# A decoder layer on one core: three reorderings in the delta-rule stage

## The chip, the cores and the metric

The kernel runs on one core of one Trainium2 chip. The metric is the device time of one execution, in microseconds. Engines are named TensorE (PE in the rows), VectorE (DVE), ScalarE (ACT), GpSimd (POOL) and SyncE (SP, which only issues DMAs). Each engine runs its own instructions strictly in the order in which they are written; between engines only semaphores order the work.

## The reference

A decoder layer with batch B = 4, T = 512 tokens and D = 512: a gated delta-rule attention with H = 16 heads (key width 96, value width 192), a small cross attention to sets, and a feed-forward layer with weights rounded to three values. The change lies in the first part:

```python
q = _causal_conv_silu(hidden_states @ Wq, conv_q)      # 4 taps along time, then silu
k = _causal_conv_silu(hidden_states @ Wk, conv_k)
v = _causal_conv_silu(hidden_states @ Wv, conv_v)
q = _l2norm(q) * DK ** (-0.5)
k = _l2norm(k)
beta = jax.nn.sigmoid(hidden_states @ Wb) * 2.0
g = -jnp.exp(A_log) * jax.nn.softplus(hidden_states @ Wa + dt_bias)

def step(S, inp):
    q_t, k_t, v_t, g_t, b_t = inp
    S = S * jnp.exp(g_t)[..., None, None]
    kv = jnp.einsum('bhk,bhkv->bhv', k_t, S)
    delta = (v_t - kv) * b_t[..., None]
    S = S + jnp.einsum('bhk,bhv->bhkv', k_t, delta)
    o = jnp.einsum('bhk,bhkv->bhv', q_t, S)
    return (S, o)
...
o = o * jax.lax.rsqrt(var + EPS) * norm_weight * jax.nn.silu(gate)
return o.reshape(B, T, VAL_DIM) @ Wo
```

## The kernel before

The kernel has four stages, one after the other: layer norm and scalars, the delta rule, the cross attention, the feed-forward layer. The delta rule takes most of the time. It is worked in 64 steps, one for each head and each chunk of 128 tokens (16 heads x 4 chunks, c = 0 to 3), all four batches at once, with a pipeline around it (steps -2 to 64). The program is written out in full; there is no loop on the chip. In step n the engines work on three chunks at a time:

- "project": the projection and convolution for chunk n + 2. Three groups j = 0, 1, 2 of 128 channels (keys with part of v, queries with part of v, the rest of v). For each, TensorE makes the product (L697, 12 matmuls with 512 columns) in a PSUM bank, ScalarE applies the first tap (`tap0`, L956), VectorE the other three (`conv`, L1163, for all but the first chunk of a head with the correction for the chunk's edge, L1169), ScalarE takes the tanh (`tanh`, L963) and copies the last three tokens to `tail` (L965), and VectorE makes silu from it (`silu`, L1184). On GpSimd `carry` (L616 to L621) makes the corrections from `tail`.
- "turn": for chunk n + 1 the transposes to token order (L717), the key products (`keys`, L735), the sums of exponents (L725, from the matrix `Gm` that GpSimd's `exponents` makes at L606), the norms of the keys (`keyscale`, L1203 to L1213, with the small `nsse` at L1208), the masked matrix LT, and the inverse of its 16x16 blocks: LT goes to DRAM and back, VectorE runs 13 small pieces (`rec(0)` to `rec(12)`, L1234 to L1259), and the blocks go through DRAM to `X` and `XT`.
- "recur": for chunk n the inverse is built up from the blocks (L763 to L800, `Y16` by VectorE at L1194), the state is read and updated (L826), and the gates are made (L814).
- "output": for chunk n - 1 `gated` (L1325) scales the output, `high` and `low` split it in two halves of 16 bits, TensorE turns it (L839) and multiplies by Wo (L857, four results in banks 4, 7, 6 and 5), and VectorE adds each to x (`add_x`, L1339).

Three orders matter here. On TensorE, within a step: the first projection, the keys, the inverse with pieces of the second projection between, then the third projection, the four output products, the gates of the first pair, `XT @ V` of the first pair (L826), gates, `XT @ V` of the second pair, and the end of the recurrence. The first `XT @ V` goes to bank 6 and waits for the third `add_x`, which reads that bank; the second goes to bank 5 and waits for the fourth. On ScalarE and VectorE the order is a tuple of (condition, function) that is walked through in each step; the change edits both tuples. On GpSimd it is the body of `step`. A wait stands in the function that issues the instruction: `past(a, "proj_done", q + 1)` in `tap0` holds ScalarE until TensorE has ended that projection.

Of the kernel before, what the change touches and what calls it, by code (L numbers as in the profile page):

```python
# [38 lines left out]
TERN = N_J // 2 + 1  # L39
# [320 lines left out]
def stage_delta_rule(nc, io, keep):  # L360

    x_sb, hhi, hlo, sc, dec, cst, bank, gam, tern_in, tern_out, smv = (keep[k] for k in ("x", "hhi", "hlo", "sc", "dec", "cst", "bank", "gam", "tern", "tern_out", "smv"))
    with ExitStack() as ctx:
# [218 lines left out]
        def _(pool):  # L582
# [20 lines left out]
            def exponents(n):  # L603

                past(pool, "dif_done", n)
                nc.gpsimd.tensor_tensor(Gm[:, :, :], over(U, 1, B),  # L606
                                        over(sc[:, G_, ds(n, 1), :].squeeze(1), 2, P), ALU.mult).then_inc(s["Gm_ready"], 1)
# [37 lines left out]
            def step(st):  # L645
                n, m, c = st.n, st.n + 1, st.c
                if st.output:
# [7 lines left out]
                    nc.gpsimd.tensor_tensor(rn[:, :], ms[:, :], mhalf[:, :], ALU.pow).then_inc(s["r_ready"], 1)  # L655
                if st.project:
                    if st.cp:
                        carry(st)
                    if not st.recur:
                        exponents(n + 2)  # L660
                if st.turn:
                    key_decay(m, st.pm)
                if st.recur:

                    past(pool, "su_done", 2 * n)
                    for i in range(B):
                        nc.gpsimd.tensor_scalar(K2[:, i, :], tok[st.p][:, i, K_AT:K_AT + DK], Em[st.p][:, i, P - 1:P], None,  # L667
                                                ALU.mult).then_inc(s["K2_ready"], 1)
                    if st.project:
                        exponents(n + 2)  # L670
                if st.turn:
# [278 lines left out]
        def _(a):  # L950
# [8 lines left out]
            def tanh(st, j):  # L959
                q, t = 3 * (st.n + 2) + j, ORDER[j]  # L960
                past(a, "conv_done", 4 * q + 4)
                past(a, "silu_done", q)
                nc.scalar.activation(th[:, :, :], y[(st.p + j) % 2][:, :, :], ACT.Tanh).then_inc(s["tanh_done"], 1)  # L963
                past(a, "corr_ready", 5 * carried(st.n + 2))
                nc.scalar.activation(tail[st.p][:, t, :, :], bank[(st.p + j) % 2][:, :].rearrange("p (b t) -> p b t", b=B)[:, :, P - 3:],  # L965
                                     ACT.Copy).then_inc(s["tail_done"], 1)

            def high_a(h, q):
# [38 lines left out]
            def step(st):  # L1007
# [101 lines left out]
                def jobs(place):  # L1109
                    for i in done_jobs(st, place):  # L1110
                        ternary(i)
# [10 lines left out]
                for go, what in ((T_, decay), (P_, lambda: tap0(st, 0)), (True, lambda: heads(0)), (T_, lambda: jobs(0)), (R_, copy_x32), (T_, lambda: tokens(st, 0)),  # L1122
                                 (R_, copy_y32), (P_, lambda: tanh(st, 0)), (R_, copy_x64), (T_, lambda: tokens(st, 1)), (O_, high), (P_, lambda: tap0(st, 1)),
                                 (R_, copy_yj), (R_, lambda: read_qs(0)), (T_, lambda: tokens(st, 2)), (R_, join), (R_, lambda: read_qs(1)),
                                 (T_, lambda: tokens(st, 3)), (O_, lambda: read_onT(0)), (O_, lambda: read_onT(1)),
                                 (P_, lambda: tanh(st, 1)), (P_, lambda: tap0(st, 2)), (True, lambda: heads(1)), (T_, lambda: jobs(1)), (T_, norms), (R_, lambda: gate_tanh(0)),
                                 (R_, lambda: read_d(0)), (R_, lambda: read_d(1)), (T_, turn_block), (P_, lambda: tanh(st, 2)),
# [9 lines left out]
        def _(v):  # L1137
# [49 lines left out]
            def step(st):  # L1187
# [182 lines left out]
                for go, what in ((T_, keyscale), (T_, masked), (R_, y16), (P_, lambda: conv(st, 0, 1)), (P_, lambda: conv(st, 0, 2)), (R_, products), (P_, lambda: conv(st, 0, 3)),  # L1370
                                 (R_, lambda: w_pair(0)), (R_, lambda: w_pair(1)), (n == TERN - 1, magnitudes), (True, lambda: lows(0)), (O_, gated), rec(0), rec(1),
                                 rec(2), rec(3), (P_, lambda: silu(st, 0)), (O_, low), (P_, lambda: conv(st, 1, 1)), (P_, lambda: conv(st, 1, 2)), rec(4),
                                 (P_, lambda: conv(st, 1, 3)), rec(5), rec(6), (True, lambda: lows(1)), (P_, lambda: silu(st, 1)), rec(7),
# [614 lines left out]
```

## Time and profile before

| | us |
|---|---|
| median of 3 runs (lowest, highest) | 2555.63 (2555.32, 2555.82) |
| the profiled execution | 2555.63 |
| its span | 2553.8 |
| TensorE busy | 2384.6 (93% of the span) |
| VectorE busy | 2097.8 (82%) |
| ScalarE busy | 1423.2 (56%) |
| GpSimd busy | 880.4 (34%) |

The span is the time between the first and the last instruction of the profiled execution. Busy times say how much work an engine has, not what sets the end: that is read from the timeline, where a row gives the start, the time taken and, in brackets, how long the engine sat idle before it and what ended that. The windows table gives for a stretch the busy time of each engine and the clock that was granted to TensorE, as a share of the full clock. The delta-rule stage lies from about 75 to about 2230 us of the span.

### The profile page before, as it was taken

What the parts mean: (1) busy time and instruction counts of PE and PEld (TensorE: products, weight loads), DVE (VectorE), ACT (ScalarE), POOL (GpSimd) and SP (SyncE); (2) the same over time, 40 slices, a digit from 0 to 9 for tenths busy, and PEclk for the clock granted to TensorE, in tenths of its full rate; (3) what the DMA queues carried; (4) which work ended last, traced back from release to release, by engine and by line L of the source; (5) the groups of instructions that cost most, each with busy time, mean ns of one, the idle gap of its engine ahead of it and who ended that gap; (6) DMA issues with size and microseconds to landing.
All of it is one profiled execution on the core that took longest, in us unless ns stands there. A gap on an engine that the chain in (4) does not pass through costs nothing. (4 is left out here: it accounts for less than half of the span.)

```text
span 2553.8 us, 55368 instructions
## 1 busy us (share of the span) xinstructions
PE 2384.6 (93%) x19896; PEld 1654.4 (65%) x19896; DVE 2097.8 (82%) x4621; ACT 1423.2 (56%) x3875; POOL 880.4 (34%) x1391
## 2 busy tenths in 40 slices
PE   3599999999999999999999999999999999787998
PEld 3267676767676767676767676767676767553443
DVE  6578888888888888988888988888888888466776
ACT  2356565656656556665666666665555554314554
POOL 0223333333333333332333333333333332115554
PEclk8789999999999999998999998999999999778999
DMA  2211121122212212221222222221111010030000
GB/s 92 64 38 51 49 51 50 52 50 52 50 52 50 52 44 60 58 56 42 51 60 55 58 57 59 58 60 35 35 34 35 21 35 21 6 129 5 22 17 26
DMA packets 289342, 120.76 MB, mean 47 GB/s; under 512 B 211462, under 2 KB 267046, under 8 KB 288556
## 3 DMA queue, kind: packets, MB, share of 16 engines
q1 hardware_dynamic: 289068, 117.21, 17.6%
q8 instruction: 159, 2.61, 0.4%
q14 instruction: 115, 0.94, 0.1%
HBM read 85.42 MB, written 31.74 MB: 46 GB/s over the span
## 5 line engine op out<-in xcount | busy, mean ns | idle before, releaser
L1163 DVE SCALAR_TENSOR_TENSOR d_y<-bank,d_cw,d_y 128x508 f32<-128x508 f32 (+2 forms) x576 | 422.4, 733 | 21.4 <-ACT d_y L956 8.9
L642 POOL TENSOR_TENSOR d_V<-d_tok,d_kinv 128x640 f32<-128x640 f32 (+1 forms) x128 | 130.0, 1036 | 454.4 <-issue 437.6
L650 POOL TENSOR_SCALAR d_ms<-d_sso 128x4 f32<-128x4 f32 x64 | 14.5, 227 | 670.2 <-ACT d_junk L1094 670.2
L1339 DVE SCALAR_TENSOR_TENSOR x<-bank,x 128x512 f32<-128x512 f32 x256 | 173.5, 678 | 47.4 <-PE bank L857 47.4
L956 ACT ACTIVATE d_y<-bank,d_cw 128x512 f32<-128x512 f32 x192 | 131.5, 685 | 107.4 <-PE bank L697 107.2
L1079 ACT ACTIVATE d_thg<-bank 128x384 f32<-128x384 f32 x128 | 62.2, 486 | 223.7 <-PE bank L814 223.7
L667 POOL TENSOR_SCALAR d_K<-d_tok,d_Em 128x96 f32<-128x96 f32 x256 | 145.1, 582 | 0.1
L1005 ACT ACTIVATE d_tok<-bank 128x384 f32<-128x384 f32 x256 | 125.5, 490 | 31.5 <-PE bank L717 27.5
L963 ACT ACTIVATE d_th<-d_y 128x512 f32<-128x512 f32 x192 | 121.6, 633 | 27.3 <-DVE d_y L1169 16.0
L1184 DVE SCALAR_TENSOR_TENSOR d_yv<-d_th,d_y 128x512 f32<-128x512 f32 x128 | 90.0, 703 | 55.5 <-ACT d_th L963 47.8
L857 PE MATMUL bank<-d_wo1h,d_onT 128*128 128x512 f16 x384 | 128.4, 389 | 4.0 <-ACT d_onT L1106 4.0
L1325 DVE SCALAR_TENSOR_TENSOR d_on<-d_O,d_rn,d_gate 128x192 f32<-128x192 f32 x256 | 128.4, 559 | 1.5 <-POOL d_rn L655 1.5
L814 PE MATMUL bank<-d_wgh,hhi 128*128 128x192 f16 x1024 | 126.3, 246 | 0.0
L814 PE MATMUL bank<-d_wgl,hhi 128*128 128x192 f16 x1024 | 126.3, 246 | 0.0
L814 PE MATMUL bank<-d_wgh,hlo 128*128 128x192 f16 x1024 | 126.3, 246 | 0.0
L697 PE MATMUL bank<-hhi,d_wa0h 128*128 128x512 f16 x384 | 107.7, 391 | 18.3 <-DVE d_wa0l L1140 15.7
L857 PE MATMUL bank<-d_wo0h,d_onT 128*128 128x512 f16 x384 | 124.7, 379 | 0.0
L1094 ACT ACTIVATE d_junk<-d_O 128x192 f32<-128x192 f32 x256 | 89.6, 351 | 54.0 <-DVE d_O L1286 40.3
L1694 POOL TENSOR_TENSOR f_zv<-f_zv,f_zg 128x512 f32<-128x512 f32 x64 | 86.8, 1356 | 88.3 <-DVE f_zv L1860 56.9
L1084 ACT ACTIVATE d_Dl<-bank 128x384 f32<-128x384 f32 x128 | 62.8, 491 | 89.7 <-PE bank L826 89.7
L697 PE MATMUL bank<-hhi,d_wa0l 128*128 128x512 f16 x384 | 108.6, 394 | 0.0
L826 PE MATMUL bank<-d_V,d_XT 128*128 128x192 f32 x512 | 108.5, 335 | 0.0
(288 smaller groups left out, 6944.2 us busy)
## 6 DMA issues: line engine op xcount, KB each, us to landing
lt_blocks<-d_LT SPq DMA_DIRECT2D x64, 256.0 KB, 2.9
d_fw<-turned_gate_w SPq DMA_DIRECT2D x32, 256.0 KB, 3.0
d_XT<-x_blocks SPq DMA_DIRECT2D x128, 64.0 KB, 2.4
d_X<-x_blocks SPq DMA_DIRECT2D x128, 64.0 KB, 2.4
d_fw<-turned_val_w SPq DMA_DIRECT2D x32, 256.0 KB, 3.0
d_fw<-turned_out_w SPq DMA_DIRECT2D x32, 256.0 KB, 2.9
d_st<-in_L_attn_Wg_dram SPq DMA_DIRECT2D x16, 384.0 KB, 4.1
ternary<-d_ft SPq DMA_DIRECT2D x48, 128.0 KB, 2.1
```

The lines of the kernel that those rows point to most:

```text
L642: last = nc.gpsimd.tensor_tensor(V[q][:, :, lo:hi], tok[q][:, :, at:at + hi - lo], over(kinv[:, :], 2, hi - lo), ALU.mult)
L667: nc.gpsimd.tensor_scalar(K2[:, i, :], tok[st.p][:, i, K_AT:K_AT + DK], Em[st.p][:, i, P - 1:P], None, ALU.mult).then_inc(s["K2_ready"], 1)
L697: last = nc.tensor.matmul(acc[:, :], wa[st.wp][w][:, k, t * P:(t + 1) * P], x[:, k, :].rearrange("p (b t) -> p b t", b=B)[:, :, st.cp * P: ...
L814: last = nc.tensor.matmul(bank[(4, 7)[pair]][:, i * DV:(i + 1) * DV], x[:, k, tile * P:(tile + 1) * P], wg[w][:, k, :], start=(e == 0), st ...
L826: last = nc.tensor.matmul(bank[at][0:rows, i * DV:(i + 1) * DV], lhsT(e), rhs(e), start=True, stop=True)
L857: last = nc.tensor.matmul(bank[(4, 7, 6, 5)[i]][:, :], o, w, start=(e == 0), stop=(e == len(terms) - 1))
L956: nc.scalar.activation(y[(st.p + j) % 2][:, :, :].rearrange("p b t -> p (b t)"), bank[(st.p + j) % 2][:, :], ACT.Copy, scale=cw[:, ds(st.k ...
L963: nc.scalar.activation(th[:, :, :], y[(st.p + j) % 2][:, :, :], ACT.Tanh).then_inc(s["tanh_done"], 1)
L1005: nc.scalar.activation(tok[st.pm][:, i, :], bank[2][:, 0:QKV], ACT.Copy).then_inc(s["tok_read"], 1)
L1163: nc.vector.scalar_tensor_tensor(out=yy[:, :, tap:], in0=pp[:, :, 0:P - tap], scalar=cw[:, ds(st.kp, 1), t, 3 - tap], in1=yy[:, :, tap:], ...
L1325: nc.vector.scalar_tensor_tensor(out=on[:, i, :], in0=O[:, i, :], scalar=rn[:, i:i + 1], in1=gate[:, i, :], op0=ALU.mult, op1=ALU.mult).th ...
L1339: nc.vector.scalar_tensor_tensor(out=xs, in0=bank[(4, 7, 6, 5)[i]][:, :], scalar=1.0 / (SO * SW), in1=xs, op0=ALU.mult, op1=ALU.add).then_ ...
```

## The change

Four instructions or functions change place; none is added and none removed. GpSimd makes `Gm` for chunk n + 2 ahead of the corrections of `carry` and of the key decay, where it stood behind the four `K2` instructions. ScalarE copies `tail` before it takes the tanh, for each of the three groups. ScalarE applies the first tap of group 2 ahead of the tanh of group 1. VectorE makes the silu of group 0 ahead of `gated` and of the first four pieces of the recursion, where it stood behind them.

```diff
--- GpSimd, step
                 if st.project:
+                    exponents(n + 2)
                     if st.cp:
                         carry(st)
-                    if not st.recur:
-                        exponents(n + 2)
...
                                                 ALU.mult).then_inc(s["K2_ready"], 1)
-                    if st.project:
-                        exponents(n + 2)
--- ScalarE, tanh
                 past(a, "conv_done", 4 * q + 4)
-                past(a, "silu_done", q)
-                nc.scalar.activation(th[:, :, :], y[(st.p + j) % 2][:, :, :], ACT.Tanh).then_inc(s["tanh_done"], 1)
                 past(a, "corr_ready", 5 * carried(st.n + 2))
                 nc.scalar.activation(tail[st.p][:, t, :, :], bank[(st.p + j) % 2][:, :].rearrange("p (b t) -> p b t", b=B)[:, :, P - 3:],
                                      ACT.Copy).then_inc(s["tail_done"], 1)
+                past(a, "silu_done", q)
+                nc.scalar.activation(th[:, :, :], y[(st.p + j) % 2][:, :, :], ACT.Tanh).then_inc(s["tanh_done"], 1)
--- ScalarE, the tuple
-                                 (P_, lambda: tanh(st, 1)), (P_, lambda: tap0(st, 2)), (True, lambda: heads(1)), ...
+                                 (P_, lambda: tap0(st, 2)), (P_, lambda: tanh(st, 1)), (True, lambda: heads(1)), ...
--- VectorE, the tuple
-                                 ..., (True, lambda: lows(0)), (O_, gated), rec(0), rec(1),
-                                 rec(2), rec(3), (P_, lambda: silu(st, 0)), (O_, low), ...
+                                 ..., (True, lambda: lows(0)), (P_, lambda: silu(st, 0)), (O_, gated), rec(0), rec(1),
+                                 rec(2), rec(3), (O_, low), ...
```

In the order of the instructions, ScalarE in the later half of an ordinary step, from the copy of the turned output (`d_onT`) to the read of the first gates (`d_thg`). Before:

```order
L1106 ACTIVATE d_onT<-bank 128x512
L963 ACTIVATE d_th<-d_y 128x512
L965 ACTIVATE d_tail<-bank 128x12
L956 ACTIVATE d_y<-bank,d_cw 128x512
L989 ACTIVATE d_fw,d_fsum<-d_fw 128x512
L1057 ACTIVATE d_sq,d_ss<-d_tok 128x96 x4
L1079 ACTIVATE d_thg<-bank 128x384
```

After (the line numbers are those of the changed file, 2 or 3 lower):

```order
L1103 ACTIVATE d_onT<-bank 128x512
L953 ACTIVATE d_y<-bank,d_cw 128x512
L960 ACTIVATE d_tail<-bank 128x12
L963 ACTIVATE d_th<-d_y 128x512
L986 ACTIVATE d_fw,d_fsum<-d_fw 128x512
L1054 ACTIVATE d_sq,d_ss<-d_tok 128x96 x4
L1076 ACTIVATE d_thg<-bank 128x384
```

The first tap `d_y` of group 2, which waits for the third projection, went ahead of the tanh `d_th` of group 1, and the tail ahead of the tanh.

VectorE in the first half of the same step, from the update of V (`d_V`) to the low half of the output (`d_ohl`); `d_on` is `gated`, `d_yv` is silu(0), the instructions on `d_XTb` are the first four pieces of the recursion. Before:

```order
L1269 SCALAR_TENSOR_TENSOR d_V<-bank,sc,d_V 128x192 x4
L1325 SCALAR_TENSOR_TENSOR d_on<-d_O,d_rn,d_gate 128x192 x4
L1234 COPY d_XTb<-d_Lb 32x8
L1240 TENSOR_TENSOR d_XTb<-d_Lb,d_XTb 32x4x2x2
L1242 TENSOR_TENSOR d_XTb<-d_XTb,d_Lb 32x4x2
L1244 TENSOR_TENSOR d_part<-d_XTb 32x8
L1184 SCALAR_TENSOR_TENSOR d_yv<-d_th,d_y 128x512
L1333 TENSOR_TENSOR d_ohl<-d_on,d_ohl 128x4x128
```

After:

```order
L1266 SCALAR_TENSOR_TENSOR d_V<-bank,sc,d_V 128x192 x4
L1181 SCALAR_TENSOR_TENSOR d_yv<-d_th,d_y 128x512
L1322 SCALAR_TENSOR_TENSOR d_on<-d_O,d_rn,d_gate 128x192 x4
L1231 COPY d_XTb<-d_Lb 32x8
L1237 TENSOR_TENSOR d_XTb<-d_Lb,d_XTb 32x4x2x2
L1239 TENSOR_TENSOR d_XTb<-d_XTb,d_Lb 32x4x2
L1241 TENSOR_TENSOR d_part<-d_XTb 32x8
L1330 TENSOR_TENSOR d_ohl<-d_on,d_ohl 128x4x128
```

silu(0) went ahead of five groups. Later in the step, silu(1), the rest of the recursion, the adds to x and silu(2) keep their order.

GpSimd at the start of a step, from the output's scale (`d_rn`) to the key decay (`d_UB`). Before:

```order
L655 TENSOR_TENSOR d_rn<-d_ms,d_mhalf 128x4
L616 TENSOR_TENSOR d_corr<-d_tail,d_cw 128x36
L619 TENSOR_TENSOR d_share<-d_tail,d_cw 128x12x2
L621 TENSOR_TENSOR d_corr<-d_corr,d_share 128x12x2
L619 TENSOR_TENSOR d_share<-d_tail,d_cw 128x12
L621 TENSOR_TENSOR d_corr<-d_corr,d_share 128x12
L627 TENSOR_TENSOR d_UB<-cst,d_Dn 128x512
```

After:

```order
L655 TENSOR_TENSOR d_rn<-d_ms,d_mhalf 128x4
L606 TENSOR_TENSOR d_Gm<-cst,sc 128x512
L616 TENSOR_TENSOR d_corr<-d_tail,d_cw 128x36
L619 TENSOR_TENSOR d_share<-d_tail,d_cw 128x12x2
L621 TENSOR_TENSOR d_corr<-d_corr,d_share 128x12x2
L619 TENSOR_TENSOR d_share<-d_tail,d_cw 128x12
L621 TENSOR_TENSOR d_corr<-d_corr,d_share 128x12
L627 TENSOR_TENSOR d_UB<-cst,d_Dn 128x512
```

`Gm` now stands between the two, and no longer behind `K2` (L667) further on.

## Rows read from the trace of the kernel before

**Rows 1.** Windows table: busy us per engine, granted clock; steps 27, 28 and 32.

```profile
1008.27:1040.65 32.38, 32.38 (x288) 23.14 (x287) 27.29 (x62) 21.03 (x58) 10.98 (x20) 1.00 0.28 73
1040.65:1072.09 31.44, 29.64 (x272) 21.01 (x271) 29.23 (x64) 20.55 (x59) 12.92 (x20) 1.00 0.19 47
1170.07:1207.58 37.51, 35.47 (x271) 24.36 (x270) 29.73 (x63) 20.59 (x58) 12.59 (x20) 0.82 0.15 39
```

**Rows 2.** Timeline (start, us, engine, line, what): TensorE in step 27.

```profile
1033.92 0.49 PE L814 MATMUL bank<-d_wgh,hlo 128*128 128x192 f16 x4
1034.25 0.84 PE L826 MATMUL bank<-d_V,d_XT 128*128 128x192 f32 x4
```

**Rows 3.** Timeline, VectorE, step 27.

```profile
1017.28 2.24 DVE L1325 SCALAR_TENSOR_TENSOR d_on<-d_O,d_rn,d_gate 128x192 f32<-128x192 f32 x4
...
1027.69 0.69 DVE L1184 SCALAR_TENSOR_TENSOR d_qT<-d_th,d_y 128x512 f32<-128x512 f32 x1 [1.41 <-ACT d_th L963]
...
1029.23 0.69 DVE L1339 SCALAR_TENSOR_TENSOR x<-bank,x 128x512 f32<-128x512 f32 x1 [0.51 <-PE bank L857]
...
1030.31 0.69 DVE L1339 SCALAR_TENSOR_TENSOR x<-bank,x 128x512 f32<-128x512 f32 x1 [0.21 <-PE bank L857]
...
1033.12 0.67 DVE L1339 SCALAR_TENSOR_TENSOR x<-bank,x 128x512 f32<-128x512 f32 x1
```

**Rows 4.** Timeline, ScalarE, step 27.

```profile
1027.00 0.66 ACT L963 ACTIVATE d_th<-d_y 128x512 f32<-128x512 f32 x1
...
1028.22 0.69 ACT L956 ACTIVATE d_y<-bank,d_cw 128x512 f32<-128x512 f32 x1 [0.49 <-PE bank L697]
1028.80 1.32 ACT L983 ACTIVATE d_wo1h<-d_st,d_nw 128x512 f16<-128x512 f32 x2
...
1038.51 0.16 ACT L965 ACTIVATE d_tail<-bank 128x12 f32<-128x12 f32 x1
1038.57 0.48 ACT L1079 ACTIVATE d_thg<-bank 128x384 f32<-128x384 f32 x1
```

**Rows 5.** Timeline, step 28: ScalarE, VectorE, then TensorE.

```profile
1059.00 0.69 ACT L956 ACTIVATE d_y<-bank,d_cw 128x512 f32<-128x512 f32 x1 [0.69 <-PE bank L697]
...
1059.70 0.67 DVE L1184 SCALAR_TENSOR_TENSOR d_qT<-d_th,d_y 128x512 f32<-128x512 f32 x1
...
1064.23 0.67 DVE L1339 SCALAR_TENSOR_TENSOR x<-bank,x 128x512 f32<-128x512 f32 x1
...
1064.70 0.49 PE L814 MATMUL bank<-d_wgh,hlo 128*128 128x192 f16 x4
1065.18 0.89 PE L826 MATMUL bank<-d_V,d_XT 128*128 128x192 f32 x4
```

**Rows 6.** Timeline around Gm and nsse: step -1, then step 28.

```profile
102.40 1.04 POOL L606 TENSOR_TENSOR d_Gm<-cst,sc 128x512 f32<-128x512 f32 x1
...
102.47 0.98 DVE L1208 SCALAR_TENSOR_TENSOR d_nsse<-d_nrec,d_mone 128x4 f32<-128x4 f32 x1
...
1043.08 0.25 POOL L616 TENSOR_TENSOR d_corr<-d_tail,d_cw 128x36 f32<-128x36 f32 x1
...
1043.19 0.16 DVE L1208 SCALAR_TENSOR_TENSOR d_nsse<-d_nrec,d_mone 128x4 f32<-128x4 f32 x1
...
1044.84 0.47 DVE L1194 SCALAR_TENSOR_TENSOR d_Y<-bank,cst 128x64 f32<-128x64 f32 x2
...
1046.12 0.31 PE L770 MATMUL bank<-d_Y,d_XT 64*64 64x32 f32 x4
...
1049.19 1.46 DVE L1325 SCALAR_TENSOR_TENSOR d_on<-d_O,d_rn,d_gate 128x192 f32<-128x192 f32 x4
```

**Rows 7.** Timeline, step -1 and the wait that follows it.

```profile
113.77 0.69 DVE L1184 SCALAR_TENSOR_TENSOR d_qT<-d_th,d_y 128x512 f32<-128x512 f32 x1
...
114.66 0.69 ACT L956 ACTIVATE d_y<-bank,d_cw 128x512 f32<-128x512 f32 x1 [0.85 <-PE bank L697]
...
126.08 1.07 PE L763 MATMUL bank<-d_X,d_LT 64*64 64x32 f32 x16 [7.18 <-DMA d_X<-x_blocks]
```

More of the change, by code:

```diff
@@ L1125, in step @@
                                  (T_, lambda: tokens(st, 3)), (O_, lambda: read_onT(0)), (O_, lambda: read_onT(1)),
-                                 (P_, lambda: tanh(st, 1)), (P_, lambda: tap0(st, 2)), (True, lambda: heads(1)), (T_, lambda: jobs(1)), (T_, norms), (R_, lambda: gate_tanh(0)),
+                                 (P_, lambda: tap0(st, 2)), (P_, lambda: tanh(st, 1)), (True, lambda: heads(1)), (T_, lambda: jobs(1)), (T_, norms), (R_, lambda: gate_tanh(0)),
                                  (R_, lambda: read_d(0)), (R_, lambda: read_d(1)), (T_, turn_block), (P_, lambda: tanh(st, 2)),
@@ L1370, in step @@
                 for go, what in ((T_, keyscale), (T_, masked), (R_, y16), (P_, lambda: conv(st, 0, 1)), (P_, lambda: conv(st, 0, 2)), (R_, products), (P_, lambda: conv(st, 0, 3)),
-                                 (R_, lambda: w_pair(0)), (R_, lambda: w_pair(1)), (n == TERN - 1, magnitudes), (True, lambda: lows(0)), (O_, gated), rec(0), rec(1),
-                                 rec(2), rec(3), (P_, lambda: silu(st, 0)), (O_, low), (P_, lambda: conv(st, 1, 1)), (P_, lambda: conv(st, 1, 2)), rec(4),
+                                 (R_, lambda: w_pair(0)), (R_, lambda: w_pair(1)), (n == TERN - 1, magnitudes), (True, lambda: lows(0)), (P_, lambda: silu(st, 0)), (O_, gated), rec(0), rec(1),
+                                 rec(2), rec(3), (O_, low), (P_, lambda: conv(st, 1, 1)), (P_, lambda: conv(st, 1, 2)), rec(4),
                                  (P_, lambda: conv(st, 1, 3)), rec(5), rec(6), (True, lambda: lows(1)), (P_, lambda: silu(st, 1)), rec(7),
```

## The prediction

> **What bounds the kernel now.** I read the windows table first, then the timeline of each engine over one step. In the delta-rule stage (steps 0 to 63, from 120 to about 2200 us) an ordinary step is bound by TensorE without a gap: from one key product to the next it is busy for 32.38 of 32.38 us, beside 27.29 us on VectorE [rows 1]. The first step of a head (c = 0) is 31.44 us long and has 31.44 - 29.64 = 1.80 us without matmuls. So the reader should ask of every moved instruction whether it reaches a matmul later, or sooner in the few places where TensorE waits.
>
> The place to look at is the end of the output projection. Step 27, the last of a head: TensorE's pair `XT @ V` of batches 0 and 1 (L826) starts at 1034.25, 0.33 after the matmul group before it (1033.92), as groups of that size follow one another, so unheld [rows 2]. That pair waits for the third `add_x` (x_added), which VectorE ran from 1033.12 for 0.67, to 1033.79 [rows 3]. The cover is 0.46 us. Before its four adds VectorE waited three times: 1.41 for the tanh of the second projection (silu 1), then 0.51 and 0.21 for TensorE's output matmuls [rows 3].
>
> **The change part by part.**
>
> *tap0(2) ahead of tanh(1) on ScalarE.* This is the large one. tanh(1) ran at 1027.00 and released silu(1) at 1027.69, 0.69 later; tap0(2) came after and had to wait for the third projection until 1028.22 [rows 3, 4]. Now tanh(1) stands behind that wait. From the rows: tap0(2) at 1028.22, the next instruction 0.58 later (1028.80), the tail copy, which is now first, another 0.06 (1038.51 to 1038.57), then 0.69 from tanh to silu: 1028.22 + 0.58 + 0.06 + 0.69 = 1029.55 [rows 4]. silu(1) starts 1.86 late. VectorE is in order, so recursion pieces 7 to 12, all four adds and the third convolution queue behind it. The two waits of 0.51 + 0.21 = 0.72 vanish, since the matmul results are there by then; 1.14 is left. The third add ends at 1033.79 + 1.14 = 1034.93, 0.68 after the pair wanted to start.
>
> To this comes the release. In step 28 (c = 0) the pair already starts late, 0.48 after the group before it (1064.70) instead of 0.33. The third add there runs from 1064.23 for 0.67, ends at 1064.90, and the pair starts at 1065.18, 0.28 after it [rows 5]. I bound the release by 0 and 0.28 and take 0.28, the only row in which this wait seems to bind. So the pair starts at 1035.21 instead of 1034.25: 0.96 us of new TensorE idle. The fourth add ends at its old time + 1.14 and the second pair stands behind the first and moves by 0.96, so its add needs only 0.18 of cover: no second stall. Nothing recovers this in the next step, because silu(1) is again tied to the end of TensorE's own third projection. Every ordinary step pays anew. Steps that both project and output are 1 to 61: 46 ordinary ones and 15 with c = 0. 46 x 0.96 = 44.2 us.
>
> With c = 0 VectorE comes late to silu(1) anyway, at 1059.70. The new time is 1059.00 + 0.58 + 0.06 + 0.69 = 1060.33, a shift of 0.63 without a wait to absorb it, and the pair is already at its limit: 15 x 0.63 = 9.5 us [rows 5]. ScalarE itself arrives later at its norms by 0.64, which its wait for the gates hides.
>
> *Tail copy ahead of tanh.* 0.06 later for tanh(0) and tanh(2), a tail released 0.5 earlier. TensorE's waits for the tail are only in the prologue. The 0.06 is in the sums above and below; else nothing.
>
> *silu(0) ahead of gated and the first four recursion pieces.* VectorE now waits for tanh(0) before gated. Gated took 2.24 for its four instructions in step 27 beside GpSimd's Gm, and 1.46 in step 28 without it [rows 3, 6]; it starts later now and runs alone, so it ends at most about a microsecond later. What hides all of it is the wait for silu(1), 1.41 before and 1.41 + 1.86 = 3.27 now [rows 3]. If that cover were gone it would cost up to 1 us a step. I cost it at nothing. The other side, a gain of VectorE time, is hidden by the same wait.
>
> *exponents (Gm) ahead of carry.* Gm goes from the end of GpSimd's burst to its start, right onto VectorE's key scale. Its own wait, for the exponent sums of the same step (L725), is over about then. In the prologue this has happened once: Gm from 102.40 for 1.04 us, and the 128x4 `nsse` (two SBUF inputs) from 102.47 took 0.98, against 0.16 in step 28 [rows 6]. It ended with Gm. Now in step 28: GpSimd would start Gm where carry starts, at 1043.08, moved by what VectorE's late output step adds relative to TensorE: 1.14 + 0.06 - 0.96 = 0.24. Gm ends at 1043.32 + 1.04 = 1044.36, nsse ends there instead of 1043.19 + 0.16 = 1043.35: 1.01 later. Y16 (L1194) ends at 1044.84 + 0.47 + 1.01 = 1046.32 and TensorE wanted it at 1046.12 (L770) [rows 6]. 0.20 of stall, x 15 = 3.0 us. In the ordinary step TensorE has no gap at all in this passage, while step 28 has 1.80 [rows 1], so I take 0 there; with the same 0.20 it would be 46 x 0.20 = 9 more. Below: 0, if the two do not collide. The Trainium skill, SBUF — State Buffer, "Who interferes with whom", says that a VectorE instruction with two SBUF inputs is blocked completely by a GpSimd instruction that reads SBUF and was issued first. By that rule the stall is the one worked out; if the port were shared in proportion it would be below 0.2. The row of 0.98 agrees with the rule. The corrections for the convolution and the key decay move 1.04 later on GpSimd; their takers (convolution 0's last add, next step's products, K2 at the step's end) come microseconds later.
>
> *Prologue.* Step -1 is bound by latency: silu(1) at 113.77, then VectorE back to back to the blocks, whose landing TensorE awaits for 7.18 us at 126.08. With tap0(2) at 114.66, silu(1) becomes 114.66 + 0.58 + 0.06 + 0.69 = 115.99: 2.2 us later, and all of it is on the path [rows 7].
>
> **Sum.** 44.2 + 9.5 + 3.0 + 2.2 = 58.9 us. The profiled execution took 2555.63 us (span 2553.8 and 1.8 around it), which is the median of the three runs. 2555.6 + 58.9 = 2614.5; I say 2614.
>
> **The rivals.**
>
> *The pair is released at once* (release 0 instead of 0.28). Ordinary steps pay 0.68, 31.3 us; with c = 0 the old 0.28 of lateness is then of another source and cover, 0.63 - 0.28 = 0.35, 5.3 us. With 3.0 + 2.2: 2597. For it: in an ordinary step the pair is unheld and no row shows what a release costs. Against: in step 28 the pair is late just behind the add [rows 5].
>
> *The clock falls more often.* In step 32, where TensorE waited for the blocks, the granted clock over the step is 0.82 (a mean between the two levels, 1.2 and 2.4 GHz) and the step takes 37.51 instead of 31.44, so 6.07 more; step 28 with 1.80 of idle stayed at 1.00 [rows 1]. The change adds idle time in these steps. If all 15 fell, of which two did already: 13 x 6.07 = 79, giving 2693; if a third more fell, 2640. Against: the new idle of 0.2 at Y16 is small and the 0.63 stands far from the others. The Trainium skill, TensorE: Matmul & The Clock Gate, "HAM oscillation — how this bites in real kernels", tells of a kernel that drops to the low clock anew in each tile because each has a wait; by it the same waits in each head could do so each time. Step 28's row says that idle of this size need not.
>
> *No change.* The 1.86 would be swallowed: VectorE's waits (0.72) and the cover (0.46) hold 1.18. It needs tap0(2) to be released 0.9 us earlier than its row. Nothing shows that. 2556.
>
> *Faster.* Gm no longer collides with gated. Gated took 2.24 us in step 27, 0.78 over the 1.46 that it takes alone. If VectorE set the pace between gated and the adds, 46 x 0.78 = 36 us would come off: 2520. It decides if VectorE has no wait in between, and the trace has one of 1.41 us [rows 3], besides a TensorE that is busy all the step [rows 1].
>
> **How the numbers follow.** Forecast 0.60 (its own range 2604 to 2626), instant release 0.18, clock 0.09, no change 0.07, faster 0.06. For this kernel about 0.2% (5 us) can be told from no change. Slower by over that: 0.87; same 0.07; faster 0.06. The range of 2592 to 2640 takes in the instant release with its Gm term at 0, and some more falls of the clock.
>
> **What would show it.** In the changed profile: silu(1)'s wait for tanh grows from 1.41 to about 3.3 us in an ordinary step; the pair `XT @ V` starts 0.7 to 1.0 us after the matmul group before it, not 0.33; step 27 takes 33.3 us instead of 32.4 from one key product to the next; nsse takes 0.5 to 1 us in every step; gated shrinks to about 1.46; and TensorE waits for Y16 in c = 0 steps alone. The forecast is wrong if the pair is unheld, if another matmul is held more than this one, or if the granted clock of the stage goes well below its present level.

## The result and the profile after

The changed kernel takes 2596.55 us (median of 4 runs, 2590.6 to 2602.45), the kernel before 2555.48 us beside it (4 runs, 2547.44 to 2555.82). The ratio is 1.0169 with a 95% interval of 1.0138 to 1.02. So the change costs 41 us. The profiled execution took 2598.32 us, with a span of 2596.2.

First the head of the profile's page, which says little: VectorE has 40 us less to do than before (2097.8), TensorE nearly the same amount, and the mean clock is 0.970 (0.964 before).

```profile
span 2596.2 us, 55340 instructions
...
PE 2380.0 (92%) x19873; PEld 1648.9 (64%) x19896; DVE 2057.7 (79%) x4621; ACT 1422.1 (55%) x3875; POOL 882.2 (34%) x1391
...
PEclk9789999999999999999999999999999999788999
```

Then the waits (engine, line, what it waited for: us in total, times, longest). A line number is two or three lower than before: L823 is the `XT @ V` pair (L826 before), L1181 silu, L1336 `add_x`.

```profile
DVE d_qT L1181 <- ACT d_th L963: 156.7, 63, 3.9
...
PE bank L823 <- DVE x L1336: 35.4, 61, 0.9
```

The first is silu(1) waiting for tanh(1): 62.5 us in 45 waits before. The second did not exist before: TensorE now waits for the third `add_x` in each of the 61 steps that project and output.

The windows table of steps 27 and 28 answers to [rows 1]: 33.16 us instead of 32.38, 32.04 instead of 31.44, both at full clock (here and below a step runs from one key product to the next; the step 28 of [rows 1] ends 0.03 behind that, so its step is 31.41). The third row is step 32, which fell to the low clock for a part of its time in the profile before (37.51 us, clock 0.82) and doesn't here.

```profile
1032.05:1065.21 33.16, 32.58 (x287) 23.15 (x286) 26.42 (x63) 21.00 (x57) 10.94 (x20) 1.00 0.27 71
1065.21:1097.25 32.04, 29.63 (x271) 20.99 (x270) 29.31 (x64) 20.47 (x58) 12.46 (x20) 1.00 0.19 46
...
1197.61:1229.51 31.90, 29.63 (x272) 20.98 (x270) 29.29 (x64) 20.57 (x58) 12.90 (x20) 1.00 0.17 46
```

The timeline of step 27 shows where the 0.78 comes from. ScalarE, answering to [rows 4]: tap0(2) now comes first, then the tail, then tanh(1).

```profile
1052.00 0.69 ACT L953 ACTIVATE d_y<-bank,d_cw 128x512 f32<-128x512 f32 x1 [1.08 <-PE bank L694]
1052.58 0.17 ACT L960 ACTIVATE d_tail<-bank 128x12 f32<-128x12 f32 x1
1052.64 0.63 ACT L963 ACTIVATE d_th<-d_y 128x512 f32<-128x512 f32 x1
```

VectorE, answering to [rows 3]. silu(1) waits 3.73 us instead of 1.41 and starts 21.25 us into the step instead of 19.42. None of the four adds has a wait of its own left.

```profile
1053.30 0.69 DVE L1181 SCALAR_TENSOR_TENSOR d_qT<-d_th,d_y 128x512 f32<-128x512 f32 x1 [3.73 <-ACT d_th L963]
...
1054.27 0.67 DVE L1336 SCALAR_TENSOR_TENSOR x<-bank,x 128x512 f32<-128x512 f32 x1
...
1055.07 0.67 DVE L1336 SCALAR_TENSOR_TENSOR x<-bank,x 128x512 f32<-128x512 f32 x1
...
1057.85 0.67 DVE L1336 SCALAR_TENSOR_TENSOR x<-bank,x 128x512 f32<-128x512 f32 x1
...
1059.44 0.67 DVE L1336 SCALAR_TENSOR_TENSOR x<-bank,x 128x512 f32<-128x512 f32 x1
```

TensorE, answering to [rows 2]. The third add ends at 1057.85 + 0.67 = 1058.52 and the pair starts 0.25 later. It starts 1.07 us behind the group before it, where it was 0.33 [rows 2].

```profile
1057.70 0.49 PE L811 MATMUL bank<-d_wgh,hlo 128*128 128x192 f16 x4
1058.77 0.89 PE L823 MATMUL bank<-d_V,d_XT 128*128 128x192 f32 x4 [0.58 <-DVE x L1336]
```

Laid side by side step for step, the two profiled executions differ like this (a windows table by key products, summed):

| | before | after | difference |
|---|---|---|---|
| 46 ordinary steps | 1506.2 | 1546.4 | +40.2, of which 46 x 0.78 = 35.9 |
| 15 steps with c = 0 | 489.5 | 487.8 | -1.7: 15 x 0.63 = +9.5, and -11.2 elsewhere |
| steps -1 and 0 | 59.8 | 61.9 | +2.1 |
| ahead of and behind these | 498.3 | 500.1 | +1.8 |

The -11.2 is nearly all from steps 32 and 44. In the profile before the granted clock fell to 0.82 over them and they took 37.51 and 37.17 us; here both are at 1.00 and take 31.90 and 33.21. Of the +40.2, the 4.3 over 35.9 are mostly waits for landed blocks (L763 before, L760 after): 3.3 us in 8 ordinary steps before, 6.1 in 13 after. Such waits and low-clock steps vary from one execution to the next: the runs of one kernel lie up to 32 us apart (2542.67 to 2574.49 for the tail copy alone).

### The profile page after: what moved, and what is told of

Read it like the earlier page. It is cut to its first block and busy times, and to the rows that moved or that the text cites. A ratio compares the mean times of both kernels' runs of the same rounds, so it can differ in the third digit from the quotient of the medians.

```text
span 2596.2 us, 55340 instructions
## 1 busy us (share of the span) xinstructions
PE 2380.0 (92%) x19873; PEld 1648.9 (64%) x19896; DVE 2057.7 (79%) x4621; ACT 1422.1 (55%) x3875; POOL 882.2 (34%) x1391
## 5 line engine op out<-in xcount | busy, mean ns | idle before, releaser
L642 POOL TENSOR_TENSOR d_V<-d_tok,d_kinv 128x640 f32<-128x640 f32 (+1 forms) x128 | 123.7, 987 | 446.9 <-issue 428.7
L1336 DVE SCALAR_TENSOR_TENSOR x<-bank,x 128x512 f32<-128x512 f32 x256 | 171.9, 671 | 22.3 <-PE bank L854 22.3
L1181 DVE SCALAR_TENSOR_TENSOR d_yv<-d_th,d_y 128x512 f32<-128x512 f32 x128 | 88.9, 695 | 110.1 <-ACT d_th L963 110.1
L1181 DVE SCALAR_TENSOR_TENSOR d_qT<-d_th,d_y 128x512 f32<-128x512 f32 x64 | 44.3, 691 | 156.7 <-ACT d_th L963 156.7
L823 PE MATMUL bank<-d_V,d_XT 128*128 128x192 f32 x512 | 110.7, 339 | 35.4 <-DVE x L1336 35.4
L672 POOL TENSOR_SCALAR d_epsq<-d_ss 128x4 f32<-128x4 f32 x64 | 31.0, 484 | 251.8 <-ACT d_sq L1054 251.8
```

The source lines that it names most:

```text
L642: last = nc.gpsimd.tensor_tensor(V[q][:, :, lo:hi], tok[q][:, :, at:at + hi - lo], over(kinv[:, :], 2, hi - lo), ALU.mult)
L823: last = nc.tensor.matmul(bank[at][0:rows, i * DV:(i + 1) * DV], lhsT(e), rhs(e), start=True, stop=True)
L1181: nc.vector.scalar_tensor_tensor(out=dst, in0=th[:, :, :], scalar=1.0, in1=y[(st.p + j) % 2][:, :, :], op0=ALU.add, op1=ALU.mult).then_inc ...
L1336: nc.vector.scalar_tensor_tensor(out=xs, in0=bank[(4, 7, 6, 5)[i]][:, :], scalar=1.0 / (SO * SW), in1=xs, op0=ALU.mult, op1=ALU.add).then_ ...
```

## The experiments

Theory A, the prediction's: the swap on ScalarE makes silu(1) late, TensorE then waits for the third `add_x`, and that is the whole loss. Rivals, with the letters of the expectations below: B, the early silu(0) does it, by making VectorE late; C, Gm at the head of GpSimd's burst does it, by holding up the key scale. The first five runs take the change apart. The kernel before measured 2557.92 us beside the first four (25 runs, 2546.93 to 2573.92).

### The swap alone

```diff
-  (P_, lambda: tanh(st, 1)), (P_, lambda: tap0(st, 2)),
+  (P_, lambda: tap0(st, 2)), (P_, lambda: tanh(st, 1)),
```

> The kernel before, with the first tap of group 2 ahead of the tanh of group 1 on ScalarE and nothing else. Theory A (the swap alone holds the first XT @ V through the late third add): TensorE is held there 61 times for 0.57 us each, an ordinary step grows by 0.75 to 0.80 us and a first step of a head by 0.6, and the time is 40 to 50 us above before, as with the whole change. Theory B (silu(0) ahead of gated and the blocks is what makes VectorE late): no hold at XT @ V, the time within 5 us of before. Theory C (Gm upon the key scale): the same as B, within 5 us.

Measured: 2596.01 us (4 runs), ratio 1.0148 (1.0112 to 1.0184). The waits of this kernel:

```profile
DVE d_qT L1184 <- ACT d_th L963: 155.2, 64, 3.8
...
PE bank L826 <- DVE x L1339: 30.8, 61, 0.5
```

Both waits are there, and the time is that of the whole change. This fits A, and neither B nor C, which had the time within 5 us of before. The wait ahead of the pair is 0.50 us a step, 0.07 less than with the tail copy ahead of tanh as well (35.4 / 61 = 0.58): the 0.06 that the prediction gave to the tail copy.

### Everything but the swap

Against the changed kernel:

```diff
-  (P_, lambda: tap0(st, 2)), (P_, lambda: tanh(st, 1)),
+  (P_, lambda: tanh(st, 1)), (P_, lambda: tap0(st, 2)),
```

> The whole change without the swap of tap and tanh: Gm early, tail first, silu(0) early. Theory A: no hold at XT @ V; what VectorE saves at gated and loses at the key scale is swallowed by its wait for the tanh of group 1; within 5 us of before, perhaps 0 to 2 us less by the prologue, where silu(0) no longer waits behind the blocks. Theory B or C: most of the 41 us is here. A third theory, that the early Gm costs TensorE at Y16 in the first step of each head: up to 3 us more, with TensorE idle before L770.

Measured: 2560.8 us (10 runs), ratio 1.0022 (0.9988 to 1.0055). TensorE has no wait for an add, and neither B nor C with 41 us is there. Its runs reach up to 2582.3, so a few us of loss can't be excluded by it. The third theory holds in small: in the c = 0 steps Gm starts some 0.04 ahead of `nsse`, which takes 1.00 to 1.03 us, and in the steps without another delay TensorE starts on Y16 0.05 after its end, at 5.55 to 5.58 us of the step. Such a step takes 31.48 instead of 31.4, so this is about 1 us in all.

### Gm alone at the head of the burst

The last line removed stands behind K2:

```diff
   if st.project:
+      exponents(n + 2)
       if st.cp: carry(st)
-      if not st.recur: exponents(n + 2)
...
-      if st.project: exponents(n + 2)
```

> The kernel before, with Gm ahead of the corrections on GpSimd and nothing else. Theory A: a 128x4 instruction of the key scale takes 0.5 to 1 us instead of 0.16 in every step, gated falls from 2.2 to 1.4 us, both are swallowed, time within 5 us of before. Theory C: slower by 20 to 40 us with TensorE held before L770 or L763.

Measured: 2557.15 us (10 runs), ratio 1.0002 (0.9982 to 1.0021). The group of `nsse` in the table of instruction groups (line, engine, operation, times | busy, mean ns | idle before):

```profile
L1205 DVE SCALAR_TENSOR_TENSOR d_nsse<-d_nrec,d_mone 128x4 f32<-128x4 f32 x64 | 41.0, 640 | 2.2
```

Its mean is 640 ns, against 184 in the swap alone, where Gm stands at its old place. So Gm does hold VectorE up, as predicted, and it costs nothing by itself that the time shows: C falls.

### silu(0) early, and the tail copy early

```diff
-  (O_, gated), rec(0), rec(1), rec(2), rec(3), (P_, lambda: silu(st, 0)), (O_, low),
+  (P_, lambda: silu(st, 0)), (O_, gated), rec(0), rec(1), rec(2), rec(3), (O_, low),
```

> The kernel before, with silu(0) ahead of gated and of the first four pieces of the recursion and nothing else. Theory A: VectorE waits 1 us for the tanh of group 0; gated ends later by 0.6 us or so, since Gm is over when it starts, and the high half on ScalarE may start up to 0.5 us late, with a little more idle at L800 in the first step of a head; within 5 us of before. Theory B: slower by 20 to 40 us, with a hold of TensorE in ordinary steps.

Measured: 2562.71 us (10 runs), ratio 1.0018 (0.9993 to 1.0043), no wait ahead of the pair, so B falls. Its waits show a smaller cost that was expected, of TensorE at L800 in c = 0 steps. Before, then here:

```profile
PE bank L800 <- ACT d_YJ L1045: 4.2, 14, 0.3
...
PE bank L800 <- ACT d_YJ L1045: 9.3, 11, 1.0
```

Ten of the c = 0 steps wait 0.79 to 0.98 us there instead of 0.33, and an undisturbed one takes 31.95 to 32.04 instead of 31.4. In the whole change, and without the swap, that wait is 0.33 again.

The tail copy alone is ScalarE's `tail` ahead of `th` in `tanh(st, j)`, as in the change; the kernel before measured 2557.85 us beside it (21 runs).

> The kernel before with one part of the change alone: on ScalarE the copy of the tail stands ahead of tanh, so tanh(j) comes one small copy (0.17 us by its row, 0.06 late in the forecast as the copy overlaps) later and the tail 0.5 us earlier. Forecast: silu(1) waits 0.1 us longer, 1.5 instead of 1.4 us, and everything behind it is hidden by the 0.46 us of cover ahead of the third add_x: no difference, 2550 to 2562. The rival (the 0.06 shows in c = 0 steps, where the cover is gone, 15 x 0.06 = 1 us) can't be told apart by the time; a result over 2566 would say that ScalarE is nearer to the path than I take it to be.

Measured: 2562.15 us (10 runs), ratio 1.0013 (0.9988 to 1.0039). Neither silu(0) nor the tail copy is told from nothing by the time.

### The changed kernel with the adds moved away from the wait

If A is the whole story, the loss must go when the third add comes earlier on VectorE, the swap kept.

```diff
-  rec(9), (P_, lambda: conv(st, 2, 1)), rec(10), (O_, lambda: add_x(2)), rec(11), (O_, lambda: add_x(3)),
+  rec(9), (O_, lambda: add_x(2)), (O_, lambda: add_x(3)), (P_, lambda: conv(st, 2, 1)), rec(10), rec(11),
```

> This is the changed kernel (2596.6 us) with one thing moved on VectorE: the third and fourth add_x stand right behind rec(9), ahead of conv(2,1) and rec(10); the swap on ScalarE stays. The theory (A: the swap makes silu(1) about 1.9 us late, and the whole loss comes from the third add_x, for which the first pair of XT @ V waits): silu(1) stays late, waiting some 3.7 us for tanh(1), but the third add comes some 1.5 us earlier than in the changed kernel, so the idle time of TensorE ahead of XT @ V (35.4 us in 61 waits) goes to below 3 us, the ordinary step back to about 32.4 us, and the time to 2550 to 2562. The rival (B: a late silu(1) costs through whatever stands behind it on VectorE, the third tap and its convolution too): conv(2,1) and silu(2) are now later still, a new hold stands at the next step's products or at the tail, and the time stays at 2585 or above.

Measured: 2597.8 us (4 runs), ratio 1.0165 (1.0137 to 1.0193). The wait ahead of the pair is gone, and not one microsecond was won. My expectation was wrong, and the rival's number, 2585 or above, came. The waits tell where the loss stands now (L767 is the product that reads Y16):

```profile
PEld bank L767 <- DVE d_Y L1191: 53.0, 61, 1.4
...
PE bank L767 <- DVE d_Y L1191: 23.6, 46, 1.2
```

In this kernel VectorE has one wait left from silu(1) at 21.68 us of the step, the 0.77 of silu(2) for tanh(2), and none from there to Y16 of the next step. It comes to the key scale late, and then `nsse` takes 0.77 under Gm. Y16 ends 6.06 us into the step, where TensorE wants it at 5.68. So a late silu(1) has two takers, one behind the other. The wait for the first had covered the second.

The second taker has most of the loss, not all of it. At the full clock the four steps of a head (c = 0, 1, 2, 3) take 31.65 + 33.44 + 33.35 + 33.35 = 131.8 us here and 31.97 + 33.59 + 33.60 + 33.16 = 132.3 in the changed kernel, 8 us less over the 15 heads. The granted clock took these back: six of the 15 c = 0 steps are below the full clock in this profile (the row is the windows table of the first, at 0.90), and one in that of the changed kernel; the mean clock is 0.961 or 0.962 in all four runs here, and 0.967 to 0.970 in the five executions of the changed kernel.

```profile
521.67:556.29 34.62, 32.80 (x271) 22.41 (x271) 29.36 (x62) 18.70 (x56) 12.15 (x20) 0.90 0.14 35
```

### The same with Gm at its old place, and with Gm alone beside it

The swap and the early adds, the rest as before:

> The swap alone (2596.0 us), with the third and fourth add_x right behind rec(9) on VectorE; Gm, silu(0) and the tail copy stay as in the kernel before. The same move made in the changed kernel took the wait ahead of XT @ V away and gained nothing: there VectorE worked without a gap from silu(1) to Y16 of the next step, and TensorE waited at the product that reads Y16 (53 us in 61 waits). If VectorE's whole run from silu(1) to the next Y16 is the second limit (theory A2: a late silu(1) has two takers, the third add and, behind it, the next step's Y16), then Gm counts here, since nsse under Gm takes 0.77 instead of 0.16 in this run of instructions: without Gm at the head of GpSimd's burst Y16 comes 0.6 earlier in the ordinary steps, the wait at Y16 is 0.1 to 0.3 us a step instead of about 0.87, and the time is 2563 to 2580. If instead the conv(2,1) that now comes later sets the end (theory A3, over silu(2) and the tail), Gm does not matter and the time is 2590 to 2600.

Measured: 2562.44 us (10 runs; before 2557.24 in 17), ratio 1.0026 (0.9998 to 1.0055). Theory A2 had 2563 to 2580, A3 2590 to 2600, so A3 falls. The swap is in, silu(1) waits as long as ever, and against the kernel before the loss is gone but for 5 us, which the interval does not quite tell from nothing:

```profile
DVE d_qT L1184 <- ACT d_th L963: 152.4, 63, 3.8
...
PEld bank L770 <- DVE d_Y L1194: 23.7, 50, 1.1
```

The waits have no row of TensorE held by an add; of its matmuls with Y16 (the row shown is of their weight loads, which run ahead) there is 1.1 us in 2 waits. The step with c = 3 takes 0.40 more (step 27 takes 32.78 instead of 32.38): the key product at its end is held for the read of the output (`d_O`) behind silu(2), which starts 1.12 later (31.48 instead of 30.36 into the step).

```profile
1045.83 0.91 PE L735 MATMUL bank<-d_yv 96*128 96x128 f32 x6 [0.24 <-DVE d_O L1286]
```

But the step with c = 0 behind it gives this back, 30.93 instead of 31.4, so that a head at the full clock takes 129.4 us, as before. The 5 us are not in these steps; in this profile six c = 0 steps are below the full clock, and three in the profile before.

Now the one part put back, Gm at the head:

> The swap and the early adds (2562.4 us) with Gm (exponents) moved to the head of GpSimd's burst, and nothing else. Alone, Gm at the head cost nothing (2557.2). If a late silu(1) makes VectorE's run of instructions to the next Y16 the limit (A2), the 0.6 us by which nsse grows under Gm now comes whole on TensorE in the ordinary steps: 46 x 0.6 = 28 us and a little, 2588 to 2598, with a wait of TensorE for Y16 of some 0.9 us a step. If it is silu(0) or the tail copy that made the difference between the two runs, the time stays at 2558 to 2568.

Measured: 2591.25 us (4 runs; before 2552.81 in 12), ratio 1.0157 (1.0114 to 1.02). So with a late silu(1) and the adds out of the way, Gm alone costs 29 us by the medians and 33 by the two ratios, where by itself it cost none. The timelines of the two kernels in step 27 show how. Without Gm at the head (VectorE, then TensorE):

```profile
1016.24 0.16 DVE L1208 SCALAR_TENSOR_TENSOR d_nsse<-d_nrec,d_mone 128x4 f32<-128x4 f32 x1
...
1017.93 0.47 DVE L1194 SCALAR_TENSOR_TENSOR d_Y<-bank,cst 128x64 f32<-128x64 f32 x2
...
1018.73 0.31 PE L770 MATMUL bank<-d_Y,d_XT 64*64 64x32 f32 x4
```

With it (GpSimd, VectorE, TensorE):

```profile
1024.49 1.04 POOL L606 TENSOR_TENSOR d_Gm<-cst,sc 128x512 f32<-128x512 f32 x1
...
1024.78 0.78 DVE L1205 SCALAR_TENSOR_TENSOR d_nsse<-d_nrec,d_mone 128x4 f32<-128x4 f32 x1
...
1027.04 0.47 DVE L1191 SCALAR_TENSOR_TENSOR d_Y<-bank,cst 128x64 f32<-128x64 f32 x2
...
1027.56 0.31 PE L767 MATMUL bank<-d_Y,d_XT 64*64 64x32 f32 x4 [0.21 <-DVE d_Y L1191]
```

In the first, Y16 ends at 1018.40 and TensorE takes it 0.33 later, unheld. In the second `nsse` takes 0.62 more, ends with Gm, and TensorE takes Y16 0.05 after its end, at 5.96 us of the step instead of 5.68. At the full clock the steps grow by 0.47 (c = 1, 2), by 0.29 (c = 3) and by 0.63 (c = 0, from 30.93 to 31.56): 31 x 0.47 + 15 x 0.29 + 15 x 0.63 = 28.4 us, close to the 29. Both profiles have six c = 0 steps below the full clock.

Gm at the head with the adds early and silu(1) on time was not run. In the kernel of the next section, which is that without Gm, Y16 ends at least 0.67 us before TensorE takes it in steps 2 to 61. That is more than the 0.62 by which `nsse` grows in step 27, so I estimate that it would cost next to nothing.

### The early adds alone, and TensorE's own gaps

> The kernel before with the third and fourth add_x right behind rec(9) on VectorE and nothing else. With silu(1) on time neither the pair of XT @ V nor Y16 is held, so nothing changes in ordinary steps and at most 0.15 us of late start of the pair in c = 0 steps: 2552 to 2560, the same. If Y16 or the convolution were near the limit here too, 2565 or more.

Measured: 2543.72 us (10 runs; before 2552.81 in 12), ratio 0.9956 (0.9933 to 0.9978). I expected no difference, and it is 9 us faster. An ordinary step is the same to 0.01. Two c = 0 steps with the same wait of 0.57 for the blocks (36 here, 56 before) take 31.20 and 31.36, since the pair there had already been late by 0.15: 15 x 0.16 = 2.4 us. The other 7 lie in waits for blocks and steps at the low clock, of which both kernels have some; whether the edit lessens them stays open.

This kernel, and not the one before, is what the swap with the adds early has to be set against: 2562 instead of 2544, with intervals of the two ratios that do not overlap. So with the adds early and Gm at its old place the swap still costs about 18 us. By the steps at the full clock it is 129.4 instead of 129.2 us a head, 3 us in all; another 7 or so are in the c = 0 steps below the full clock, six instead of three in the profiles. The rest is open.

The last two edits fill the waits that TensorE has in c = 0 steps (0.89 us for ScalarE at L779, some 0.6 or more for the blocks at L763) with work that needs nothing new:

```diff
   turn(0)
+  if c == 0: proj(1, 1, 6)
   y_32(st)
-  proj(1, 1, 6)
+  if c: proj(1, 1, 6)
```

> The kernel before, but in the steps with c = 0 TensorE makes the projection piece proj(1, 1, 6) ahead of y_32 instead of behind it. In these steps TensorE waited 0.8 to 0.9 us in this place (its part of the 1.8 us of idle of step 28) while the piece that needs nothing stood behind. If TensorE is what bounds these steps, the wait is filled: 14 or 15 x 0.9 = about 13 us less, 2540 to 2547, and fewer c = 0 steps at the low granted clock. The rival (the wait is only moved on: y_32 later makes x_64 and the blocks later by as much): the idle time shows up at the next wait and the time stays at 2552 to 2560.

Measured: 2540.54 us (10 runs; before 2557.85 in 21), ratio 0.9945 (0.9925 to 0.9966). The wait at L779 went from 0.89 to 0.46, not to nothing, and an undisturbed c = 0 step from 31.4 to 30.97, so 15 x 0.43 = 6.5 us of the 17, where I had 13. The profile has one of these steps at over 34 us, and three before. So the rest lies in the low-clock steps as far as one profile of each can say, and the time inside my range owes something to luck.

> As the run with the projection piece ahead of y_32 in c = 0 steps, and in the same steps the queries of TensorE ahead of y_16 too, into its wait of about 0.5 us for the landed blocks or for VectorE. If TensorE bounds: a further 15 x 0.5 = 7 us less, 2533 to 2541, and no step at the low clock. The rival (the queue of DMAs or VectorE sets this place, and the wait is only moved on): as the other run within 3 us, or slower if the delayed y_16 is itself on the path of the blocks.

Measured: 2540.72 us (6 runs), ratio 0.9933 (0.991 to 0.9956), which is what the rival said: the same, within 3 us (my own range of 2533 to 2541 takes it in too). The queries ahead of `y_16` fill the wait for the blocks, and the pair now comes early enough to wait for the third add: this is the taker of the changed kernel again, in nine steps of 0.58.

```profile
PE bank L826 <- DVE x L1345: 5.3, 9, 0.6
```

> The kernel before (no swap) with the projection piece and the queries moved into TensorE's waits in c = 0 steps, and the third and fourth add_x early on VectorE. In the run without the early adds most c = 0 steps got a new wait of 0.58 us ahead of XT @ V for the third add. With silu(1) on time, VectorE has slack to the next Y16 (it waits 0.26 to 0.39 us for the key product and Y16 is there before TensorE wants it), so the early adds should cost nothing in ordinary steps and take these 0.58 us: 15 x 0.5 = 8 us less than without them, 2528 to 2537. The rival: the wait moves on to the next Y16 and the time stays at 2537 to 2545.

Measured: 2531.59 us (6 runs; before 2557.24 in 17), ratio 0.9907 (0.9883 to 0.993). With all three edits and without the change, this is the version that beats both kernels, by 26 us and by 65. Its windows of steps 27 and 28: the ordinary step is bound by TensorE as before, the c = 0 step is 0.74 us shorter than before; five others take 30.2, some 1.2 less than an undisturbed one before.

```profile
996.66:1029.04 32.38, 32.38 (x288) 23.15 (x287) 27.48 (x63) 20.96 (x58) 10.99 (x20) 1.00 0.27 73
1029.04:1059.71 30.67, 29.32 (x271) 21.02 (x270) 28.96 (x63) 20.26 (x57) 12.87 (x20) 1.00 0.20 48
```

What the runs say together, by which of the three pieces are in. "Head" is the time of its four steps at the full clock in the profile, "low" how many of the 15 c = 0 steps are below the full clock in it.

| swap | adds early | Gm at the head | median, us | head, us | low |
|---|---|---|---|---|---|
| no | no | no | 2553 to 2558 | 129.4 | 3 |
| no | no | yes | 2557 | 129.4 | 6 |
| no | yes | no | 2544 | 129.2 | 3 |
| yes | no | no | 2596 | 132.1 | 3 |
| yes | no | yes, with the rest | 2597 | 132.3 | 1 |
| yes | yes | no | 2562 | 129.4 | 6 |
| yes | yes | yes | 2591 | 131.3 | 6 |
| yes | yes | yes, with the rest | 2598 | 131.8 | 6 |

The head column is what the mechanism explains. The low column is not explained by it: a step at 0.82 takes some 6 us more, one at 0.90 about 3, and which steps they are differs from one execution to the next.

## Why the prediction came out as it did

Forecast 2614, measured 2596.55: inside the range, 17 us under the forecast, slower as said. Term by term:

**Ordinary steps: the mechanism right, the term too large.** 46 x 0.96 = 44.2 was predicted, 46 x 0.78 = 35.9 measured. The place (the pair of `XT @ V`), the cause (the third `add_x`), the number of steps (all 61) and the chain from tap0(2) to silu(1) (1.30 us measured, 1.33 in the sum) are as predicted. The step that failed is "The two waits of 0.51 + 0.21 = 0.72 vanish", with the 1.14 that it leaves. From silu(1) to the third add it is 1033.12 - 1027.69 = 5.43 us in [rows 3] and 1057.85 - 1053.30 = 4.55 in the rows above: 0.88 was absorbed. Taken by pieces, silu(1) to the first add lost 0.57 where the bracket said 0.51, first to second 0.28 where it said 0.21, and 0.03 came behind that. A wait that goes gives back its bracket and some 0.06 more: in the rows after, an add that does not wait starts 0.06 to 0.07 before the end of the instruction ahead of it. The rest is small: 0.03 from the chain, 0.03 from the release (0.25, not 0.28), and 0.04 the other way, as the held pair takes 0.89 instead of 0.84.

**c = 0: right in size.** 0.63 predicted [rows 5], 32.04 - 31.41 = 0.63 measured in step 28, 15 times.

**Y16 under Gm: the term missed.** 15 x 0.20 = 3.0 us was predicted for c = 0 steps, and no c = 0 step of the changed kernel has a wait at L767. The step that failed is the order of the two starts, Gm and `nsse`. My own sum had Gm start at 1043.32 and `nsse` at 1043.19, which is ahead of it. In the changed kernel it is so:

```profile
1067.88 1.04 POOL L606 TENSOR_TENSOR d_Gm<-cst,sc 128x512 f32<-128x512 f32 x1
...
1067.75 0.16 DVE L1205 SCALAR_TENSOR_TENSOR d_nsse<-d_nrec,d_mone 128x4 f32<-128x4 f32 x1
...
1068.16 0.78 DVE L1210 TENSOR_TENSOR d_Dn<-d_nrec,sc 128x4 f32<-128x4 f32 x1
...
1070.02 0.47 DVE L1191 SCALAR_TENSOR_TENSOR d_Y<-bank,cst 128x64 f32<-128x64 f32 x2
...
1070.62 0.31 PE L767 MATMUL bank<-d_Y,d_XT 64*64 64x32 f32 x4
```

`nsse` takes the 0.16 of [rows 6], and the next instruction with two inputs in SBUF, `Dn`, takes 0.78 instead of 0.16 in step 28 before: 0.62 lost, not the 1.01 of the sum, and with that Y16 (end 1070.49) comes 0.13 before TensorE starts on it. `nsse` takes 0.52 to 0.76 in 44 of the 46 ordinary steps (0.83 and 1.03 in the others), and 0.16 in each c = 0 step; the forecast of 0.5 to 1 in every step was wrong for these 15. Where silu(1) is on time, in the run without the swap, Gm starts first there and the predicted collision comes. The Trainium skill, SBUF — State Buffer, "Who interferes with whom", says that the one issued first keeps the other out altogether; the rows agree, down to which of the two small instructions is hit and to its end, 1068.94, beside Gm's at 1068.92.

**Prologue.** 2.2 predicted [rows 7], 2.1 measured over steps -1 and 0. silu(1) started at 115.66 instead of 113.77, 1.9 later, and TensorE got its blocks 2.6 later; these two steps together take 59.0 to 61.0 us in the kernels without the swap (59.8 before) that keep TensorE's order in them, so the agreement to 0.1 is luck.

**Gated, silu(0), tail at nothing.** Gated shrank to 1.40 us from 2.24 and gave no time, as VectorE waits behind it. For the whole change the runs bear this out; silu(0) by itself has a small cost at L800, as above.

**The clock.** The rival that more c = 0 steps fall (chance 0.09) did not come: the mean clock is 0.967 to 0.970 in the five executions, and 0.964 in the profile before. The 15 new waits of 0.57 us ahead of the pair left the granted clock at 1.00 in 14 of the 15 steps; step 24 is at 0.90 in both profiles. The Trainium skill, TensorE: Matmul & The Clock Gate, "HAM oscillation — how this bites in real kernels", tells of a kernel that drops to the low clock in each tile, with a wait of about 3 to 5 us in each. The waits of this kernel also come in each head, but are shorter, and they do not drop the clock each time. The fall that I took from step 32 is in one profile and not in the other.

**Instant release** (chance 0.18, 2597) named almost the measured time and is not what happened: the release is 0.25, as taken, so it was close by luck. The time is lower than forecast by the mis-sized step (46 x 0.18 = 8.3 us), the Y16 term that did not come (3.0) and low-clock steps. With the first two set right the sum is 35.9 + 9.5 + 2.1 = 47.5 us over 2555.6, or 2603. The medians say 41 and the two profiles 42.7: the profile before had two low-clock steps that the one after had not.

**What the prediction left out.** "Nothing recovers this in the next step" was true, and its other half was not asked: what else is late when silu(1) is. VectorE runs nearly without a gap from silu(1) to Y16 of the next step. That second limit lies so close behind the first that moving the adds away, with Gm at the head, leaves 2.4 of the 2.9 us that a head had lost, and what it wins is lost again to the clock. For the time of this change it did not matter. For whoever wants to mend it, it is the main thing.

## What to carry to other kernels

A delay of an instruction in a busy engine's list is worth what its first taker can't absorb, and taking that taker away shows the next one: list all that the late engine owes to the bound engine, with the slack of each, before you mend the one that the waits show. An edit that costs nothing alone can cost all of its own length once other edits have used up that slack; here Gm at the head cost 0 in the kernel before, and 29 us with silu(1) late and the adds out of the way. Set each such run against the kernel that differs from it by that one piece: against the kernel before, the swap with the adds early looks free (5 us), against the early adds alone it costs 18. And look for gaps of the bound engine that independent work behind them can fill: that came with 17 us here at once, and 26 with the adds early as well, which alone gave 9.

## What was not expected of the hardware

- A wait costs more than its bracket in the timeline: taking waits of 0.51 and 0.21 us off VectorE gave 0.57 and 0.28 back, 0.06 and 0.07 more, since without a wait an instruction starts that much before the end of the one ahead.
- TensorE started 0.25 us after the end of the VectorE add that released it (128 x 128 f32 weights), and 0.05 us after Y16 (64 x 64, f32). So of the 0.58 that each step waits for the add, 0.25 is the release.
- A 128x4 instruction of VectorE with two inputs in SBUF grew from 0.16 to between 0.52 and 1.03 us under a GpSimd instruction of 1.04, and the reciprocal between them with one input stayed at 0.18 under the same.
- The granted clock was 0.82 over c = 0 steps (37.0 to 37.9 us instead of 31.4) in none to two of the 15 in a profile, and in other steps in the next: always behind a wait of 1.25 to 1.54 us for the blocks, while waits of 1.42 and 1.59 in other steps left it at full speed. In others it was 0.85 to 0.95, most of them without such a wait, so that one to six of the 15 are below the full clock. In ordinary steps it never fell. What picks the step wasn't found.
